# Routing in two phases: ten batches ranked ahead of the other six, with more row buffers and gathers in flight

## The edit

Ten batches (EB) are selected, ranked and inverted first, and ET = 13 full tiles are made of them: the number of full tiles that ten batches must give, however the choices fall. The choices that fill no such tile go, with the other six batches, into the LT = 26 late tiles. The first phase is written into the last steps of attention, whose last two pairs are unrolled in a new order; the second phase is spread over the first tiles of the expert loop, its inverse in tile 8. There are 13 row buffers (HELD) in place of 8, and nine gathers (AHEAD) are issued ahead of the loop in place of three. The x2 table in DRAM gets a spare first row, and token numbers are taken apart from the sum of two inverses, one for each of a token's choices. The selection takes ten or six batches at a time in place of twelve or four. Cut to its core:

```diff
-DVE_ROWS, POOL_ROWS, ACT_ROWS = range(0, 13), range(13, 20), range(20, TOPK * B)
+EB, LB = 10, 6
+NE, NL = TOPK * EB, TOPK * LB
+ET = -(-(EB * T * TOPK - E * (P - 1)) // P)
+LT = TILES - ET
+LATE_INVERSE = 8
+
+ACT_EARLY, POOL_EARLY, DVE_EARLY = (0, 1, 2, 3, 10, 11, 12, 13), (4, 5, 6, 7, 14, 15, 16), (8, 9, 17, 18, 19)
+ACT_LATE, DVE_LATE = (20, 21, 22, 23, 24, 26, 27, 28), (25, 29, 30, 31)
...
-LATE = 4
-FILL = ((0, 3, 2, 0, 0), (7, 4, 3, 5, 0), (15, 0, 0, 0, 3))
+LATE = 6
 RING = 3
 ROW = D + TOPK
-HELD = 8
+HELD = 13
+AHEAD = 9
...
+            sp.wait_ge(gate_ok, 2)
+            store_gates(0, EB)
+            for s in range(2):
+                sp.wait_ge(x2_out[s], 64)
             sp.sem_inc(x2_saved, 1)
-            sp.wait_ge(gate_ok, 2)
-            for q in range(2):
-                sp.dma_start(gate_rows[:, :, q, :], gate_pair[:].rearrange("p (j q) c -> p j q c", q=2)[:, :, q, :]).then_inc(
-                    gates_saved, 16)
+            sp.wait_ge(gate_ok, 4)
+            sp.wait_ge(first_row_ok, 48)
+            store_gates(EB, B)
...
+            pe.wait_ge(chosen_ok, 1)
+            before(place_e[:, 0:1, :], 0, 1, True)
+            above(place_e[:, 1:, :], 0, True)
+            before(place_e[:, 1:EB, :], 1, EB, False)
+            for b in range(1, EB):
+                last = above(place_e[:, b + 1:, :], b, False)
+            last.then_inc(place_ok, 1)
...
+            for b in range(EB):
+                above(place_l, b, b == 0)
+            keep_busy(11, ident, "t")
+            pe.wait_ge(tile_is_ok, 1)
+            for c in range(TOPK):
+                names = range(c * EB, (c + 1) * EB)
+                for n in names:
+                    if n in ACT_EARLY:
+                        pe.wait_ge(row_hot3_ok, ACT_EARLY.index(n) + 1)
+                    elif n in POOL_EARLY:
+                        pe.wait_ge(row_hot2_ok, POOL_EARLY.index(n) + 1)
+                    else:
+                        pe.wait_ge(row_hot_ok, DVE_EARLY.index(n) + 1)
+                    if n == 0:
+                        pe.wait_ge(logits_ok, 8)
+                    last = nc.tensor.matmul(inv_e[c], row_hot[:, n, :], tile_is_e[:, n, :],
+                                            start=(n == names[0]), stop=(n == names[-1]))
+            last.then_inc(inv_ok, 1)
+            keep_busy(8, ident, "t")
             pe.wait_ge(chosen_ok, 2)
...
+            before(place_l[:, 0:LB, :], EB, B, False)
+            for b in range(EB, B):
+                last = above(place_l[:, b - EB + 1:, :], b, False)
             last.then_inc(place_ok, 1)
...
+            keep_busy(4, ident, "t")
...
+                    if k == LATE_INVERSE:
+                        pe.wait_ge(tile_is_ok, 3)
+                        for c in range(TOPK):
+                            names = [*range(c * EB, (c + 1) * EB), *range(NE + c * LB, NE + (c + 1) * LB)]
+                            for n in names:
+                                if n in ACT_LATE:
+                                    pe.wait_ge(row_hot3_ok, len(ACT_EARLY) + ACT_LATE.index(n) + 1)
+                                elif n in DVE_LATE:
+                                    pe.wait_ge(row_hot_ok, len(DVE_EARLY) + DVE_LATE.index(n) + 1)
+                                nc.tensor.matmul(inv_l[c], row_hot[:, n, :], tile_is_l[:, n, :],
+                                                 start=(n == names[0]), stop=(n == names[-1]))
+                    if k == LATE_INVERSE + 3:
+                        pe.wait_ge(gather_ok, 2)
...
             dve.wait_ge(place_ok, 1)
...
+            note("placed", nc.vector.tensor_tensor(placed[:, 0:NE, :].rearrange("p (c b) e -> p c b e", c=TOPK), picks[0],
+                                                   place_e[:, 0:EB, :].unsqueeze(1).to_broadcast([P, TOPK, EB, E]), ALU.mult))
+            root(sd2, rs2, sd2_ok, rs2_ok, 6)
+            offset(shift2, mv2, rs2, shift2_ok)
+            shift_by_top(0, EB)
+            dve.wait_ge(av_ok, 8)
+            stats(r2_7, st1, st1_ok)
+            dve.wait_ge(x1b_ok, 1)
+            moments(8, st1, mv1, st1_ok, mv1_ok)
+            after_op("placed")
+            note("rank", nc.vector.tensor_reduce(rank[:, 0:NE], placed[:, 0:NE, :], AX_X, ALU.add))
+            after_op("rank")
+            note("part", nc.vector.tensor_scalar(part[:, 0:NE], rank[:, 0:NE], -HALF, 1.0 / P, ALU.add, ALU.mult))
+            root(sd1, rs1, sd1_ok, rs1_ok, 8)
+            offset(shift1, mv1, rs1, shift1_ok)
+            after_op("part")
+            note("tile_in", nc.vector.tensor_scalar(tile_in[:, 0:NE], part[:, 0:NE], ROUND, -ROUND, ALU.add, ALU.add))
+            after_op("tile_in")
+            nc.vector.scalar_tensor_tensor(row_no[:, 0:NE], tile_in[:, 0:NE], -float(P), rank[:, 0:NE],
+                                           ALU.mult, ALU.add).then_inc(row_no_ok, 1)
+            dve.wait_ge(x2_free, 8)
+            dve.wait_ge(x2_ok, 7)
+            first_half(x2[1], r2_7, mv1, rs1, x2_ok)
+
+            nc.vector.tensor_scalar(need[:], place_e[:, EB, :], -HALF, 1.0 / P, ALU.add, ALU.mult).then_inc(rank_ok, 1)
+            dve.wait_ge(rank_ok, 1)
+            note("upto", nc.vector.tensor_scalar(upto[0][:, E:], need[:], ROUND, -ROUND, ALU.add, ALU.add))
+            running(0)
             dve.wait_ge(row_no_ok, 1)
-            for n in DVE_ROWS:
-                nc.vector.tensor_scalar(row_hot[:, n, :], half[:, H_ROW:H_ROW + P], row_no[:, n:n + 1],
-                                        const[:, C_CODE + n:C_CODE + n + 1], ALU.is_equal, ALU.mult).then_inc(row_hot_ok, 1)
-
+            make_row(DVE_EARLY[0])
...
+            numbers(inv_e, early)
+            select(1, 0, 3)
+            select(1, 0, 4)
+            select(1, 0, 5)
+            select(1, 1, 0)
+            shift_by_top(EB, B)
+            for part_no in range(1, 6):
+                select(1, 1, part_no)
+            for part_no in range(3):
+                targets(inv_e, early, part_no)
+            dve.wait_ge(place_ok, 2)
+            note("placed", nc.vector.tensor_tensor(placed[:, NE:, :].rearrange("p (c b) e -> p c b e", c=TOPK), picks[1],
+                                                   place_l[:, 0:LB, :].unsqueeze(1).to_broadcast([P, TOPK, LB, E]), ALU.mult))
+            nc.vector.tensor_scalar(need[:], place_l[:, LB, :], HALF, 1.0 / P, ALU.add, ALU.mult).then_inc(rank_ok, 1)
+            after_op("placed")
+            note("rank", nc.vector.tensor_reduce(rank[:, NE:], placed[:, NE:, :], AX_X, ALU.add))
+            dve.wait_ge(rank_ok, 2)
+            note("tiles", nc.vector.tensor_scalar(offset_e[:], need[:], ROUND, -ROUND, ALU.add, ALU.add))
...
+            def late_routing(k):
+
+                if k == -1:
+                    note("full", nc.vector.tensor_tensor(full[:], caps[:, 1, :], caps[:, 0, :], ALU.subtract))
+                    after_op("rank")
+                    note("part", nc.vector.tensor_scalar(part[:, NE:], rank[:, NE:], -HALF, 1.0 / P, ALU.add, ALU.mult))
+                    after_op("full")
+                    note("upto", nc.vector.tensor_tensor(upto[0][:, E:], offset_e[:], full[:], ALU.subtract))
+                    after_op("part")
+                    note("tile_in", nc.vector.tensor_scalar(tile_in[:, NE:], part[:, NE:], ROUND, -ROUND, ALU.add, ALU.add))
+                    running(0)
...
+                if k == 3 or k == 4:
+                    rows = slice(0, TOPK * B // 2) if k == 3 else slice(TOPK * B // 2, TOPK * B)
+                    after_op("tile_no")
+                    nc.vector.tensor_tensor(tile_is_l[:, rows, :],
+                                            half[:, H_ROW:H_ROW + LT].unsqueeze(1).to_broadcast([P, TOPK * B // 2, LT]),
+                                            tile_no[:, rows].unsqueeze(2).to_broadcast([P, TOPK * B // 2, LT]),
+                                            ALU.is_equal).then_inc(tile_is_ok, 1)
+                if k == 4:
+                    dve.wait_ge(row_no_ok, 2)
+                if k == 5:
+                    make_row(DVE_LATE[0])
+                    make_row(DVE_LATE[1])
+                if k == 6:
+                    make_row(DVE_LATE[2])
+                    gates(EB, B, 3)
+                if k == 7:
+                    make_row(DVE_LATE[3])
+                    gates(EB, B, 4)
+                if k == LATE_INVERSE:
+                    numbers(inv_l, late)
+                    targets(inv_l, late, 0)
...
+            def early_row(place):
+                if place + 1 < len(ACT_EARLY):
+                    distance(ACT_EARLY[place + 1], place + 1)
+                make_row(ACT_EARLY[place], place)
+
+            act.wait_ge(half_in, 16)
+            act.wait_ge(row_no_ok, 1)
+            distance(ACT_EARLY[0], 0)
+            early_row(0)
             act.wait_ge(shift_ok, 1)
...
+            nc.scalar.activation(expd[:, :, 0:EB], shifted[:, :, 0:EB], ACT.Exp).then_inc(exp_ok, 1)
+            early_row(1)
+            act.wait_ge(lg_ok, 7)
```

(148 more changed lines are left out.)

495 lines of the change are left out of this document (365 added, 130 removed).

## The computation

```python
x = _layernorm(x + attn(x, Wk, Wv, Wo, freqs))      # v = x @ Wv.T, rotated, summed over time, rotated back, @ Wo.T
x = _layernorm(x + xattn(x, ctx, ctx))              # decayed scores, divided by max(|row sum|, 1), times ctx
# experts, N = 2048 tokens, E = 8, two per token
logits = jnp.einsum('nh,eh->ne', xt, router_w)
probs = jax.nn.softmax(logits, axis=-1)
scores, expert_idx = jax.lax.top_k(probs, 2)
scores = scores / jnp.sum(scores, axis=-1, keepdims=True)
h = jnp.einsum('nh,ehd->end', xt, up_proj)
hidden = jax.nn.silu(h[..., :D]) * h[..., D:]
out_e = jnp.einsum('end,edh->enh', hidden, down_proj)
out = jnp.einsum('ne,enh->nh', gate, out_e)
x = _layernorm(x + out)
```

## The kernel as it stood

| | before |
|---|---|
| median of three runs | 251.29 us |
| profiled execution: its own time | 253.51 us |
| profiled execution: span | 251.6 us |
| busy: PE / DVE / ACT / POOL | 209.8 / 165.2 / 107.0 / 150.9 us |
| mean granted clock of TensorE | 0.939 |
| chain of waits, share: PE / DVE / POOL / issue / DMA | 43% / 16% / 14% / 10% / 10% |

### Its profile

The page is one execution under the profiler, slowest core; times in us unless marked ns, Lnnn a source line. Parts: engine busy times, 40 slices in busy tenths (PEclk is TensorE's granted clock), DMA queues, the critical chain, the costliest instruction groups (busy, mean ns, idle before and its releaser), DMA issues.

```text
span 251.6 us, 4803 instructions
## 1 busy us (share of the span) xinstructions
PE 209.8 (83%) x1403; PEld 186.0 (74%) x1403; DVE 165.2 (66%) x496; ACT 107.0 (43%) x268; POOL 150.9 (60%) x137
## 2 busy tenths in 40 slices
PE   7857979999999999877899999999999999991000
PEld 7746879889899888876788888887788888870000
DVE  3946688988988788488256565565465655650384
ACT  3251324424523411355255445554454545540094
POOL 0364659668677531056736777767777777643580
PEclk9979999999999999996899999999999999998555
DMA  6954456776775101101222332323333233311995
GB/s 229 398 208 167 108 188 170 246 233 173 238 192 172 42 1 44 43 1 5 84 63 78 110 94 84 101 74 105 105 99 96 73 107 99 101 38 31 416 364 191
DMA packets 17238, 33.78 MB, mean 134 GB/s; under 512 B 4829, under 2 KB 7648, under 8 KB 17216
## 3 DMA queue, kind: packets, MB, share of 16 engines
q1 hardware_dynamic: 12752, 21.78, 26.4%
q0 software_dynamic: 3744, 9.35, 12.7%
q10 hardware_dynamic: 720, 2.36, 2.4%
HBM read 25.08 MB, written 9.32 MB: 137 GB/s over the span
## 4 chain that ended last, share of the span: by engine, by line
PE 43%; DVE 16%; POOL 14%; issue 10%; DMA 10%; ACT 4%; POOLq 1%; SPq 0%; DVEq 0%; ACTq 0%
POOL y_dram L1037 7%; PE p_c L558 6%; POOL keep L1018 6%; PE p_y L474 6%; DMA keep<-x_dram,gather_idx 5%; DMA space<-y_dram 4%; PE p_v L413 3%; PE p_c L431 3%; PE p_v L558 3%; PE p_s L458 3%; PE p_a L493 2%; PE p_r L502 2%; PE p_v L402 2%; PE p_c L402 2%; DVE x L668 2%
## 5 line engine op out<-in xcount | busy, mean ns | idle before, releaser
L1037 POOL DMA_INDIRECT y_dram<-keep,scatter_idx x39 | 39.5, 1013 | 19.4 <-issue 10.1
L1018 POOL DMA_INDIRECT keep<-x_dram,gather_idx x39 | 38.1, 978 | 15.3 <-issue 9.1
L558 PE MATMUL p_c<-w_hi,parts 128*128 x104 | 34.6, 414 | 0.0
L835 DVE TENSOR_TENSOR cs<-p_c,cs 128x256 f32<-128x256 f32 x26 | 11.0, 424 | 25.2 <-ACT cs L947 25.2
L1003 POOL TENSOR_TENSOR w_lo<-keep,w_hi 128x1536 fp32r<-128x1536 f32 (+1 forms) x8 | 27.5, 3439 | 0.0
L935 ACT ACTIVATE parts<-p_y 128x256 fp32r<-128x256 f32 x39 | 15.0, 385 | 27.0 <-PE p_y L584 27.0
L828 DVE TENSOR_TENSOR parts<-p_y,parts 128x256 fp32r<-128x256 f32 x39 | 16.5, 424 | 7.0 <-ACT parts L935 6.6
L994 POOL TENSOR_TENSOR cs<-space,vinv 128x256 f32<-128x256 f32 x16 | 9.5, 616 | 18.9 <-DVE vinv L737 15.3
L474 PE MATMUL p_y<-wo,space 128*128 128x256 f32 x64 | 17.3, 418 | 2.8 <-POOL space L986 2.8
L558 PEld LDWEIGHTS p_c<-w_hi,parts 128*128 128x128 f32 x104 | 17.7, 189 | 2.3
L947 ACT ACTIVATE cs<-p_c 128x256 f32<-128x256 f32 x26 | 10.0, 386 | 20.0 <-PE p_c L558 20.0
(11 more groups left out here) (173 smaller groups left out, 531.3 us busy)
## 6 DMA issues: line engine op xcount, KB each, us to landing
keep<-in_weights SPq DMA_DIRECT2D x8, 768.0 KB, 4.6
space<-in_xT SPq DMA_DIRECT2D x8, 256.0 KB, 3.3
keep<-in_x SPq DMA_DIRECT2D x8, 256.0 KB, 3.3
space<-in_ctxT SPq DMA_DIRECT2D x8, 256.0 KB, 3.4
space<-in_ctxt SPq DMA_DIRECT2D x8, 256.0 KB, 3.3
x_dram<-x SPq DMA_DIRECT2D x8, 256.0 KB, 3.7
space<-y_dram SPq DMA_DIRECT2D x4, 512.0 KB, 7.8
space<-y_dram ACTq DMA_DIRECT2D x4, 512.0 KB, 8.1
```

Of the source, the lines that this page charges most:

```text
L558: last = nc.tensor.matmul(dst, lhs[:, k, :], w[:].rearrange("p e n -> p (e n)")[:, bass.ds(start + col + k * width, width)], start=(n == 0 ...
L1018: nc.gpsimd.indirect_dma_start(xs[k % HELD], None, x2_dram, bass.IndirectOffsetOnAxis(ap=gather_idx[:, k:k + 1], axis=0)).then_inc(xs_ok[k ...
L1037: nc.gpsimd.indirect_dma_start(y_dram, bass.IndirectOffsetOnAxis(ap=scatter_idx[:, k - 2:k - 1], axis=0), xs[s][:, 0:D], None, bounds_chec ...
```

## Timing with the edit

The kernel now needs 5.1% less time.

The changed kernel took 239.78 us (median of four, 238.29 to 240.40) against 251.25 us, ratio 0.9492, 95% interval [0.9443, 0.9540]: 11.5 us faster by the medians, 12.8 us by the ratio. A second set of executions gave a ratio of 0.9504 [0.9448, 0.9560], 239.57 us.

A forecast was written before the change was run, and what follows sets the result against it. The prediction took one serial routing stretch between attention and experts as the bound, with TensorE setting the pace after it. Sum: 251.3 - 12.6 + 2 + 1.5 + 1 = 243.2 us; predicted 243, range 238.5 to 248 us.

The forecast's parts named there:

- The cause that was named: Between attention and experts: ranking ten batches during the last two attention pairs removes most of the 17.7 us routing stretch.
- The sum up to the first transpose: Between attention and experts: row numbers at about 98 us, first gather 106.5, first transpose 109.6, 12.6 us earlier.
- what is given back inside the loop: Expert loop: late inverse costs 2 us, VectorE's second selection and placing 1 to 2, late rows 1.
- that thirteen buffers bring little in a stream that TensorE already fills: Expert loop: thirteen buffers and nine gathers at once bring little; no term for them in the sum.
- The way to the other side: In 13 early loop tiles late routing starves TensorE over half a microsecond each, attention grows 4 us; 253 us, slower 0.05.

## Looking back

### Why the prediction was wrong

The cause that was named is right, a second one was missed, and the gain was put too low: forecast 243 us and a gain of 8.3 us, measured 239.8 us (238.5 by the ratio, the very edge of the range of 238.5 to 248) and a gain of 11.5 to 12.8.

- **Main cause.** The first ten batches are ranked before the last pair's logits exist, and attention ends sooner, so the expert loop begins 12.9 us earlier, counted from the sixth pair's product in cross attention to the first expert transpose (44.55 us before, 31.65 after), and everything behind that point keeps its length. With selection and ranking held until the last logits, and all else of the change in place, 7.0 of these 12.9 us were gone and the kernel took 0.971 of the time of the kernel before in place of 0.950 (245.6 and 239.6 us, on two chips). The other 5.9 us are the end of attention, 4.6 us shorter (the last router product ends 22.2 us after the sixth pair's product in place of 26.8), where the change unrolls the last pairs and shares their norms between VectorE and ScalarE (read from the diff; its steps were not tried apart), and 1.3 us in the shorter first phase.
- **The sum up to the first transpose: right as a number, not in each step.** I wrote row numbers at about 98 us, first gather at 106.5, first transpose at 109.6, 12.6 us earlier. Counted on from the sixth pair's product, which lay 1.8 us earlier in that profile, they came at 96.2, 106.1 and 109.3. But I took the last x2 to stay at about 101.5 us and gave the whole gain to routing. Counted in the same way it came at 96.8, and over a third of the gain is the shorter end of attention, which I had not seen in the diff: the sum came out right with one of its two sources unnamed. I also had the seven rows on GpSimd come last, 7.4 us after the row numbers. They took 5.6 us, and the last rows were ScalarE's, 8.0 us after the row numbers: that these errors nearly cancelled is luck.
- **The step that failed: what is given back inside the loop.** Of the gain I gave back, for the second phase that now stands in the expert loop (the late routing), 2 us for the late inverse, 1.5 for VectorE's second selection at the first tiles, 1 for late rows, 4.5 in all. The loop went from 105.38 to 104.86 us: nothing was given back. With the late inverse, the late rows and the other work of the second phase left out of the loop, it took 2.13 us less: they cost 2.1 where I had 3 us for inverse and rows alone. The inverse is 1.2 us of that (one tile of 3.74 us in place of 2.54), since its rows are ready and its 32 products run at 0.03 us each; I had priced them from a row in which products waited for rows to be made, at half clock (13 in 1.73 us, beside 12 with ready rows in 0.58). The second selection and its placing, which I had at 1.5 us, were over at 106.8 us, before the first transpose at 107.45, and the first tiles lost 0.5 us in all against the kernel before. From the fifth tile on the late rows cost nothing that shows: up to the inverse each tile took 2.53 to 2.56 us.
- **The second part of that step: that thirteen buffers bring little in a stream that TensorE already fills.** The stream was 97% filled, and part of the missing 3% was TensorE waiting for gathers, 1.74 us in four waits whose tiles took 2.4 us more than the others, as GpSimd needs 2.60 us a tile for its gather and scatter and TensorE 2.54. In the changed kernel one wait of 0.3 us is left. Thirteen buffers and nine gathers put alone into the kernel before took 1.9 us from its loop and 0.6% of its time. Yet with eight buffers in the changed kernel its time was the same (239.5 against 239.6 us), so what I wrote holds for the changed kernel. There the late inverse holds TensorE up between the transposes of the tenth and the eleventh tile, and GpSimd gains a lead: with eight buffers the first wait came at the 37th tile, in the kernel before at the 13th. Either way the waits that vanished (2.4 us by the tiles) pay for the late routing (2.1 us), and I had not looked for them.
- **The way to the other side** (late routing starves TensorE in each early tile, its clock falls, attention grows by 4 us) did not come: the granted clock was 1.00 from 108 us to the end of the loop, the early tiles up to the inverse lost 0.5 us together, and attention shrank.

On GpSimd's pace, the Trainium skill (Perfetto Trace Analysis, section Per-instruction lifecycle, on GpSimd's DMA instructions) says that the profile's end of such an instruction is the end of descriptor generation, not of the data. The trace agrees: the first gather is 1.19 us busy on GpSimd from 104.27, and TensorE reads its rows at 107.45, 3.2 us after the issue and 2.0 us behind the end of that busy time. So the queue pays 0.98 us for a gather and 1.01 us for a scatter, each with 0.30 us behind it. The landing of a gather sets how far ahead it must be issued, and the landing of a scatter when its row buffer is free: in the kernel before GpSimd waited 0.99 us for one, ahead of its gather at 136.08 us.

### What to carry to other kernels

Where a routing or index stage stands between two large stages, ask which part of its input is complete early, and start the second stage on that part; what remains can hide in the second stage if its engines have idle time there. Price small work that moves into a full stream by a row in which its inputs were ready, and not by one in which it waited for them. Read the pace of every queue in a steady loop, also of the one that looks idle: an engine that needs 2.60 us a tile beside one of 2.54 costs nothing for twelve tiles and 2.4 us over 39. And filler products must end before what TensorE waits for is there: 45 of them, where 24 were enough, held a product up for 3.1 us here.

### What the runs showed of the hardware

Between 10 and 20 us all kernels run the same work, and TensorE idles for 2.75 us ahead of the first pair's output product. In five of eight profiled executions that product then ran at half clock for some of its length, in three at full clock. One row of each, windows from 16 to 18 us of the kernel before and of the changed one (columns: busy of PE, PEld, DVE, ACT, POOL, granted clock, DMA share, GB/s):

```profile
16.00:18.00 2.00, 1.80 (x4) 1.51 (x5) 0.00 (x0) 0.85 (x1) 2.00 (x3) 0.50 0.01 4
```

```profile
16.00:18.00 2.00, 1.60 (x7) 1.44 (x8) 0.18 (x1) 1.05 (x1) 2.00 (x3) 1.00 0.00 1
```

The clock was 0.50 (1.2 GHz) in the first and 1.00 (2.4 GHz) in the second; eight loads and products took 3.52 us and 1.99 us, and the sixth pair's product came 1.2 to 2.2 us later in the executions with the slow form (77.0 to 77.9 against 75.7 to 75.9 us). This is most of the 1.8 us in the first line of the table of stretches, and about as large as the effects of single parts of this change: compare stretches behind a common point, not spans.

The same one-hot rows on GpSimd (128x128, f16) took 1.07 us each in the kernel before and 0.80 in the changed one (5.61 us for seven). What slowed them before was not tested.
